# The prologue of a gated cross-attention and ternary-FFN kernel is rewritten, and its weight preparation moved

### What does this kernel compute?

```python
def _bitlinear(x, w_latent):
    scale = clip(mean(abs(w_latent), axis=1, keepdims=True), 1e-05, None)
    tern = clip(round(w_latent / scale), -1.0, 1.0)
    return x @ (tern * scale).T          # value of the straight-through form

def ffn(x):
    h = _bitlinear(x, w_fc) + gate * (x @ v.T @ fast_b.T @ u.T)
    r = maximum(h, 0.0)
    return _bitlinear(r * r, w_proj)

def xattn(x, ctx):                        # q from layernorm(x), k and v from ctx
    logits = einsum('bhqd,bhkd->bhqk', q, k) / sqrt(16)
    attn = softmax(where(mask, logits, -inf))
    return (attn @ v) @ Wo + bo

x = x + tanh(g_xattn) * xattn(layernorm(x), ctx)
x = x + tanh(g_ffn) * ffn(layernorm(x))
```

### Which lines change?

The prologue does three things in another order or manner. The first group's four projections go to banks of their own (`x_bank`), keys ahead of queries, with the query biases added on VectorE instead of ScalarE. The first group's stacks are copied whole (512 columns) rather than by halves, with half of the copies issued by SyncE and half by ScalarE. The loads of the feed-forward weights are issued after the first group's mask row, and the steps that prepare them (Sums, RowScale, Scales, Signs, OverHalf, Ternary, LowWeights) move from the prologue into the blocks of group 0 and group 1; the normalisation of group 1 (XStats, XNorm) stands before the first scores on all engines' lists, and the values of the first sequences behind them. The reciprocals of the 1024 scales are taken over 8 columns (`fc_inverse`) and spread by TensorE into a bank, instead of over 128x1024. The memset of `vals` moves from GpSimd to VectorE. In the blocks of every group, XStats moves from behind `Evict 1` to ahead of `Up 0` and XRstd to behind `Square 0`, and `SqLow 1` moves from ahead of `S1 3` to behind `AttnLow 1`.

```diff
@@ -106,21 +106,20 @@
         (0, "Turn2", 0), (0, "AttnHigh", 0), (0, "Max", 2, 1),
         (-1, "LowRank"), (-1, "LowHigh"), (0, "AttnLow", 0), (-1, "LowLow"),
         (0, "S2", 1), (0, "Exp", 1, 0), (0, "Exp", 1, 1), (1, "StackQ", 0),
-        (0, "Out", 0), (0, "OutSum", 0),
+        (0, "Out", 0), (0, "OutSum", 0), (2, "XStats"),
         (-1, "Up", 0),
-        (0, "Shift", 2), (0, "MaxRow", 2), (0, "ShiftLoad", 2), (-1, "Relu", 0), (-1, "Square", 0),
+        (0, "Shift", 2), (0, "MaxRow", 2), (0, "ShiftLoad", 2), (-1, "Relu", 0), (-1, "Square", 0), (2, "XRstd"),
         (1, "XProj", 3), (1, "Bias", 3), (1, "StackK", 0), (-1, "SqLow", 0),
-        (0, "Mix", 1, 0), (0, "Mix", 1, 1), (0, "Evict", 1), (2, "XStats"), (2, "XRstd"),
+        (0, "Mix", 1, 0), (0, "Mix", 1, 1), (0, "Evict", 1),
         (-1, "Up", 1), (-1, "Relu", 1), (-1, "Square", 1),
     ]
     block3 = [
-        (-1, "SqLow", 1),
         (0, "S1", 3),
         (0, "Turn4", 1),
         (0, "Max", 3, 0), (0, "Norm4", 1),
         (-1, "Up", 2), (-1, "Relu", 2), (-1, "Square", 2),
         (1, "XVal", 0),
-        (0, "Turn2", 1), (0, "AttnHigh", 1), (0, "Max", 3, 1), (0, "AttnLow", 1),
...
@@ -133,11 +132,23 @@
         (-1, "Up", 6), (-1, "Relu", 6), (-1, "Square", 6), (-1, "SqLow", 5),
         (1, "XVal", 1), (1, "ValSum", 1),
     ]
-    if not before:
-        block0 += [(0, "Ternary", 0)]
-        block1 += [(0, "OverHalf", 2), (0, "LowWeights", 0)]
-        block2 += [(0, "OverHalf", 3), (0, "LowWeights", 1), (0, "Ternary", 1)]
-        block3 += [(0, "LowWeights", 2)]
+    if before == 0:
+        block0 = [
+            (0, "S1", 0),
+            (0, "Max", 0, 0), (0, "XVal", 0), (0, "ValSum", 0), (0, "Max", 0, 1), (0, "XVal", 1), (0, "ValSum", 1),
+            (0, "Shift", 0), (0, "MaxRow", 0), (0, "ShiftLoad", 0),
+            (0, "XVal", 2), (0, "ValSum", 2),
+            (1, "XTurn", 0), (1, "XTHigh", 0), (1, "XTLow", 0), (1, "XTurn", 1), (1, "XTHigh", 1), (1, "XTLow", 1),
+            (0, "ResBias", 0), (2, "XLoad"),
+        ]
+        block1[5:5] = [(0, "Sums", 0)]
+        block1 += [(0, "RowScale"), (0, "Signs", 0), (0, "OverHalf", 0), (0, "OverHalf", 1)]
+        block2 += [(0, "Ternary", 0), (0, "Sums", 1), (0, "Scales"), (0, "Signs", 1)]
+        block3[2:2] = [(0, "Sums", 2)]
+        block3 += [(0, "LowWeights", 0), (0, "LowWeights", 1), (0, "OverHalf", 2), (0, "OverHalf", 3)]
+    if before == 1:
+        block0 = [(-1, "Ternary", 1)] + block0 + [(-1, "LowWeights", 2)]
+        block1 += [(-1, "LowWeights", 3)]
     return [step for block in (block0, block1, block2, block3) for step in block if -before <= step[0] <= after]
 
...
@@ -198,16 +209,15 @@
 
 def stages_before():
 
-    turns = [(0, name, half) for half in range(2) for name in ("XTurn", "XTHigh", "XTLow")]
-    values = [(0, name, b) for b in range(PAIRS) for name in ("XVal", "ValSum")]
+    turns = [(0, name, half) for name in ("XTurn", "XTHigh", "XTLow") for half in range(2)]
     project = [[(0, "XProj", m), (0, "Bias", m)] for m in range(2 * DC)]
-    return [(0, "XStats"), (0, "XRstd"), (0, "XNorm"), (0, "Weights", 0), *turns, (0, "CtxHigh"), (0, "CtxLow"),
-            (1, "XLoad"), (1, "CLoad"), (0, "Load", 0),
-            *project[0], (0, "Absolute"), (0, "Sums", 0), *project[1], (0, "RowScale"), *project[2], (0, "Inverse", 0),
-            *project[3], (0, "StackQ", 0), (0, "StackK", 0), (0, "Inverse", 1),
-            (0, "Weights", 1), (0, "Sums", 1), (0, "Inverse", 2), (0, "Scales"), (0, "Signs", 0),
-            (0, "Signs", 1), *values, (0, "Inverse", 3), (1, "XStats"), (1, "XRstd"), (0, "OverHalf", 0),
-            (0, "OverHalf", 1), (1, "XNorm")]
+    return [(0, "XStats"), (0, "XRstd"), (0, "Mask"), (0, "XNorm"), (0, "Weights", 0), (0, "CtxHigh"), (0, "CtxLow"),
+            (0, "XTurn", 0), (0, "XTurn", 1), (0, "XTHigh", 0), (0, "XTHigh", 1), (0, "XTLow", 0), (0, "XTLow", 1),
+            (1, "XLoad"), (0, "FirstMask"), (0, "FcLoads"), (0, "Gates"),
+            (0, "XProj", 2), (0, "Bias", 2), (0, "XProj", 3), (0, "Bias", 3), (0, "FirstStack", 1),
+            (0, "XProj", 0), (0, "FirstBias", 0), (0, "XProj", 1), (0, "FirstBias", 1), (0, "FirstStack", 0),
+            (1, "XStats"), (1, "XRstd"), (1, "XNorm"), (0, "Weights", 1),
+            (1, "CLoad"), (0, "Load", 0), (0, "LowLoads"), (0, "Absolute")]
 
 
...
@@ -345,6 +360,13 @@
                 return bank_score[:, b, 0:D]
             return bank_x[:, 0:D] if bank == "x" else bank_f[:, b % 2, 0:D]
 
+        mask_row = kept[0:GROUPS, 0:2, :].rearrange("p b n -> p (b n)")
+        def x_bank(g, n):
+
+            if not first_group(g):
+                return bank_x[:, :]
+            return bank_score[:, n, :] if n < 4 else bank_f[:, n - 4, :]
+
         w_in = x1_and_norm[:, :, :, :].rearrange("p a (w c) n -> p (a w) c n", c=DC)
 
...
@@ -488,6 +514,30 @@
                     sp.wait_ge(qk_biased, 2 * DC * (g + 1))
                 stack(g, half, 1, k_stack, k_stacked)
 
+            def first_mask(g):
+                sp.wait_ge(mask_written, 16)
+                sp.wait_ge(pool_consts, STACK_CONSTS)
+                sp.dma_start(k_stack[ROW_MASK:P:QUAD, :, :], scratch_mask[0:1, :].unsqueeze(1).to_broadcast([4, 4, TOK])
+                             ).then_inc(k_stacked[0], 16)
+
+            def first_stack(g, which):
+
+                tile, done = ((q_stack, q_stacked), (k_stack, k_stacked))[which]
+                sp.wait_ge(qk_biased, DC if which == 1 else 2 * DC)
+                for i in range(P // DEPTH // 2):
+                    base, slot = QUAD * (i // 2), DC * (i % 2)
+                    sp.dma_start(tile[base:base + DEPTH, slot:slot + DC, :],
+                                 qk[DEPTH * i:DEPTH * (i + 1), which, :, :]).then_inc(done[0], 16)
+
+            def fc_loads(g):
+                sp.dma_start(fc_in[:, :, :], w_fc_t.rearrange("(c p) n -> p c n", p=P)).then_inc(fc_loaded, 16)
+                sp.dma_start(pj_in[:, :, :], w_proj_t.rearrange("(c p) n -> p c n", p=P)).then_inc(fc_loaded, 16)
+
+            def low_loads(g):
...
@@ -499,29 +549,21 @@
                                  ).then_inc(w_loaded[half], 16)
 
...
+            sp.dma_start(c_in[:, :, :], ctx_t[:, 0:TOK].rearrange("(c p) t -> p c t", p=P)).then_inc(c_loaded, 16)
             for n, b in enumerate((bq, bk)):
-                sp.dma_start(bias_qk[:, n, :], b).then_inc(small_loaded, 16)
...
@@ -539,19 +581,28 @@
                 if step == 0:
                     pe.wait_ge(abs_made, 1)
                     pe.wait_ge(consts_made, 1)
...
                         mm = split_product(bank_f[:, n, :], [(ones[:, :], fc_abs[:, c, n * 512:(n + 1) * 512]) for c in range(DC)])
                     mm.then_inc(sums_made, 1)
                     return
+                if step == 2:
+
+                    pe.wait_ge(inverse_made, 1)
+                    for u in range(HC):
+                        mm = pe.matmul(bank_f[:, u // 4, (u % 4) * P:(u % 4 + 1) * P], fc_inverse[:, u:u + 1].to_broadcast([P, P]),
+                                       ident[:, :], start=True, stop=True)
...
                 pe.wait_ge(abs_made, 2)
-                split_product(bank_mix[:, 0:D], [(ones[:, :], pj_abs[:, c, :]) for c in range(HC)])
+                pe.wait_ge(row_scaled, 1)
+                split_product(bank_f[:, 0, 0:D], [(ones[:, :], pj_abs[:, c, :]) for c in range(HC)])
                 for u in range(HC):
-                    split_product(bank_mix[:, D + u:D + u + 1],
-                                  [(fc_abs[:, c, u * P:(u + 1) * P], ones[:, 0:1]) for c in range(DC)])
+                    pe.matmul(bank_f[:, 0, D + u:D + u + 1], scale_row[:, u * P:(u + 1) * P], ident[:, 0:1], start=True, stop=True)
 
                 pe.wait_ge(low_loaded, 16 * LOW_LOADS)
                 for c in range(DC):
-                    mm = pe.matmul(bank_mix[:, FV_COL + c * RANK:FV_COL + (c + 1) * RANK], v_in[:, c * P:(c + 1) * P],
+                    mm = pe.matmul(bank_f[:, 0, FV_COL + c * RANK:FV_COL + (c + 1) * RANK], v_in[:, c * P:(c + 1) * P],
                                    fb_in[:, :], start=True, stop=True)
                 mm.then_inc(sums_made, 1)
...
                                           x_in[:, 2 * half + n, c * P:(c + 1) * P], ident[:, :])
                 mm.then_inc(x_turned, 1)
 
             def x_proj(g, m):
                 which, c = m // DC, m % DC
                 hi, lo = (xt_hi, xt_lo) if which == 0 else (ct_hi, ct_lo)
+                pe.wait_ge(w_split, 1)
                 if m == 0:
                     pe.wait_ge(xt_lo_made, 2 * g + 2)
                     need(pe, vals_made, SG * g)
-                    need(pe, w_split, 1)
-                else:
+                elif not first_group(g):
                     pe.wait_ge(qk_biased, 2 * DC * g + m)
                 if m == DC:
                     pe.wait_ge(ct_hi_made, g + 1)
-                    pe.wait_ge(ct_lo_made, g + 1)
```

(121 more changed lines are left out.)

36 lines of the change are left out of this document (11 added, 25 removed).

### What did one profiled run look like?

How to read it: one execution, slowest core, us unless ns; L and a number is a source line. 1 busy time by engine, 2 the same in 40 slices (tenths; PEclk the granted TensorE clock), 3 DMA queues, 4 the chain that set the end, 5 groups by cost and what they waited for, 6 DMA issues and landing times.

```text
span 517.4 us, 13127 instructions
## 1 busy us (share of the span) xinstructions
PE 441.6 (85%) x4968; PEld 362.2 (70%) x4968; DVE 302.4 (58%) x621; ACT 253.7 (49%) x409; POOL 184.9 (36%) x205
## 2 busy tenths in 40 slices
PE   1687188667989998899899989999899999979986
PEld 0366066555767976798688868887688778857885
DVE  4065756664677545855586555655775466555544
ACT  2450033235565365735573556446653674368624
POOL 5101423412153423433342434333444143236444
PEclk9995569779999998999999997999899999999999
DMA  6810013101410241015101510042102210210001
GB/s 209 280 31 13 1 43 120 49 2 43 124 24 23 63 140 30 23 34 156 36 29 30 155 37 26 15 114 77 23 27 60 60 36 22 58 44 2 22 22 41
DMA packets 32430, 30.31 MB, mean 59 GB/s; under 512 B 6368, under 2 KB 29944, under 8 KB 32384
## 3 DMA queue, kind: packets, MB, share of 16 engines
q1 hardware_dynamic: 32384, 29.69, 20.2%
HBM read 16.80 MB, written 4.21 MB: 41 GB/s over the span
## 4 chain that ended last, share of the span: by engine, by line
PE 52%; issue 20%; DVE 11%; POOL 8%; ACT 4%; SPq 2%; DMA 1%; POOLq 0%; DVEq 0%; ACTq 0%
PE bank_x L534 7%; PE bank_f L708 7%; PE bank_score L631 6%; PE bank_f L735 4%; PE bank_mix L647 4%; PE bank_mix L534 4%; PE bank_f L736 4%; POOL square L1079 4%; PE bank_score L609 4%; DVE maxima L965 4%; ACT relu L840 2%; PE bank_f L711 2%; PE bank_mix L654 2%; PE bank_x L566 1%; PE bank_mix L660 1%
## 5 line engine op out<-in xcount | busy, mean ns | idle before, releaser
L1079 POOL TENSOR_TENSOR square<-relu 128x512 f32<-128x512 f32 (+1 forms) x72 | 72.6, 1009 | 90.1 <-ACT relu L840 87.9
L965 DVE TENSOR_REDUCE maxima<-bank_score 128x8 f32<-128x1024 f32 x64 | 77.8, 1218 | 32.8 <-PE bank_score L609 32.8
L1022 DVE TENSOR_TENSOR sq_lo<-square,sq_hi 128x512 fp32r<-128x512 f32 (+1 forms) x72 | 48.5, 678 | 51.1 <-POOL square L1079 51.0
L799 ACT ACTIVATE probs<-bank_score 128x1024 f32<-128x1024 f32 x64 | 62.0, 1022 | 21.9 <-PE bank_score L631 21.5
L840 ACT ACTIVATE relu<-bank_f,fc_scale 128x512 f32<-128x512 f32 (+1 forms) x72 | 45.4, 631 | 36.2 <-PE bank_f L711 36.1
L1085 POOL TENSOR_TENSOR kept<-y,kept 128x256 f32<-128x256 f32 x32 | 23.7, 741 | 89.7 <-DVE y L1028 89.6
L735 PE MATMUL bank_f<-pj_tern,sq_hi 128*128 128x256 f32 x200 | 50.6, 291 | 0.0
L736 PE MATMUL bank_f<-pj_tern,sq_lo 128*128 128x256 f32 x200 | 48.6, 281 | 0.0
L708 PE MATMUL bank_f<-nt_hi,fc_tern 128*128 128x512 f32 (+1 forms) x144 | 47.6, 413 | 0.0
L631 PE MATMUL bank_score<-q_stack,k_stack 18*128 18x128 f32 x1024 | 41.1, 301 | 3.4 <-DVE maxima L965 1.8
L631 PEld LDWEIGHTS bank_score<-q_stack,k_stack 18*128 18x128 f32 x1024 | 34.9, 203 | 12.6 <-issue 8.7
(11 more groups left out here) (132 smaller groups left out, 896.0 us busy)
## 6 DMA issues: line engine op xcount, KB each, us to landing
x_in<-in_x SPq DMA_DIRECT2D x8, 512.0 KB, 3.9
c_in<-in_ctx_t SPq DMA_DIRECT2D x8, 512.0 KB, 4.7
res<-in_x SPq DMA_DIRECT2D x16, 256.0 KB, 2.8
q_stack<-qk SPq DMA_DIRECT2D x128, 32.0 KB, 2.0
k_stack<-qk SPq DMA_DIRECT2D x128, 32.0 KB
out_x<-kept SPq DMA_DIRECT2D x16, 256.0 KB, 3.0
q_stack<-max_rows SPq DMA_DIRECT2D x128, 2.0 KB
fc_in<-in_w_fc_t SPq DMA_DIRECT2D x1, 1024.0 KB, 8.1
```

Source lines behind the costliest of these rows:

```text
L799: act.activation(probs[:, 8 * t:8 * (t + 1), :].rearrange("p h t -> p (h t)"), bank_score[:, 2 * t:2 * t + 2, :].rearrange("p r n -> p (r ...
L965: dve.tensor_reduce(maxima[:, b, 0:HEADS].rearrange("p (j r) -> p r j", r=QUARTERS)[:, 2 * t:2 * t + 2, :], bank_score[:, 2 * t:2 * t + 2, ...
L1022: dve.tensor_tensor(sq_lo[:, u, cols], square[:, u % 2, cols], sq_hi[:, u, cols].bitcast(F32), ALU.subtract).then_inc(sq_lo_made, 1)
L1079: pool.tensor_tensor(square[:, u % 2, cols], relu[:, u % 2, cols], relu[:, u % 2, cols], ALU.mult).then_inc(square_made, 1)
```

### What were the times without the change?

| what | value |
|---|---|
| time, median of 3 | 520.35 us |
| the profiled execution's own time | 519.18 us |
| its span on the core | 517.4 us |
| mean granted TensorE clock | 0.941 of full speed |
| TensorE busy | 441.6 us (85%) |
| VectorE busy | 302.4 us (58%) |
| ScalarE busy | 253.7 us (49%) |
| GpSimd busy | 184.9 us (36%) |
| DMA rate, mean over the span | 59 GB/s |

### What did the forecast say?

TensorE was taken to set the pace in steady groups, with waits binding the chain ahead of them. From 520.35 us, 22 for the earlier group 1 and 1 for the moved steps were subtracted: 497 us, range 487 to 508.

### What happened to the run time?

The edit saved 7.0% of the run time.

The changed kernel takes 483.57 us (median of 4 runs, 481.13 to 484.85) beside 519.97 us for the kernel before in the same series; the ratio is 0.9297, with a 95% interval of 0.9246 to 0.9347. The profiled execution took 484.59 us, with a span of 482.8 us.

A forecast was written before the change was run, and what follows sets the result against it.

The forecast's parts named there:

- the moved steps were counted as 1 us for all groups together: Steady groups: moved XStats and SqLow win at most a little of TensorE's 2.75 us idle, counted as 1 us over all groups.
- First scores near 30 us: Start of group 0: first scores can start near 30 us instead of 45.28, 15 us earlier.
- The projections: Prologue: first projection still biased near 18 us, all four near 21.5, no longer waiting for one bank or the weight sums.
- a landing of 2 us: Prologue stack copies: eight to a queue cost 5.2 us, plus about 2 us to land.
- Second pass of scores near 41 us: Group 0: second pass comes near 41 us instead of 70.03, about 29 us earlier.
- The wait of 13 us for the maxima: Group 0, between first scores and VectorE's maxima: this wait of 13 us mostly goes.
- Group 1 near 80 us: End of group 0: group 1 starts near 80 us instead of 101.77, 22 us earlier.
- 7 us for what moved into group 0: Group 0: weight preparation now among its blocks, half of it in gaps, leaves an estimated 7 us on the path.
- The way to a slower kernel: Seven groups: earlier XStats and later SqLow hold scores and squares 3.5 us each, ending near 522 us; slower given 0.04.

### Why the forecast had the direction right and the size wrong

**What the change did.** It shortened the time by 36.4 us, and it is two changes of about the same worth. The three moved steps alone, in the old kernel, took it from 519.25 to 500.29 us; the new prologue alone to 503.77, with the first scores at 30.31 us instead of 45.28 and those of group 1 at 82.22 instead of 101.77. Of the moved steps one does it all: with the step that subtracts the high part of square 1 (`SqLow 1`) alone behind the fourth sequence's maxima the kernel took 499.83 us.

**The step that failed: the moved steps were counted as 1 us for all groups together; they are worth 19 us.** The forecast reasoned that TensorE idles only 2.75 us in a steady stretch of 55, and took the moves to win nearly none of it. Two things were wrong. The idle time was neither counted once for each group nor followed to the place that makes it, one stall of 2.32 us out of the 2.75: VectorE takes its steps in the listed order, and in each group its maxima of the fourth sequence stood behind a subtraction that waits for GpSimd's square, which in turn stood behind the statistics of the group after next (`XStats`, `XRstd`). In group 4 the scores were done at 303.99 us, VectorE had been idle since 303.76 and took the maxima at 306.88, and TensorE stood 2.32 us. And the busy time was read as work: from 310.60 to 316.70 TensorE was busy without a gap at a granted clock of 0.50, 32 matmuls of the second pass taking 2.09 us instead of 1.17. The clock of that stretch stood in the same line of the profile (0.94) and wasn't priced. The interval from the fourth sequence's scores to the next group's was 13.5 to 18.1 us and became 12.48 in every group; in group 4 5.6 us were won (18.07 less 12.48), of which the stall itself is 2.3, and in all six of these intervals 19.0 us, of which the stalls themselves (five of 2.0 to 2.3 us and one of 0.8) are 11.8. In the three groups where half clock followed the stall, 13.2 us were won for 6.7 us of stall; in the three where it didn't, 5.8 us for 5.2.

The Trainium skill says in "PSUM — Partial Sum Buffer", section "Engine vs sequencer instructions", that the queues of ScalarE, VectorE and GpSimd are strict FIFO; the trace agrees, since VectorE stood idle for 2.51 us, and for 2.3 of them the fourth sequence's scores were ready for it. The Trainium skill's "TensorE: Matmul & The Clock Gate", section "Part 1: The HAM clock gate", says that half clock is the default and that activity releases it; the trace agrees in that 1.2 GHz follows a stall and 2.4 GHz comes back under work, but here a stall of the same length was followed by half clock in some groups only (a clock of 0.5 behind 308.77 us, none between 250 and 265 us, where TensorE had stood 2.31 us).

**That these statistics stood late was a part of it**: with their two steps alone moved ahead the square is made sooner, 0.82 us of the stall is left, the clock stays at 1.00, and the kernel took 507.28 us, 12.0 us of the 19.

**First scores near 30 us: measured 31.58, right by luck, as two errors cancel.** The projections were done sooner than forecast (the first bias ends at 14.36 us, not near 18, and the last at 18.72, not near 21.5), and all copies of the stacks were issued by 21.5. But a landing of 2 us was counted, and the last copy took 10.7, as it was issued while the 2 MB of feed-forward weights were being moved. With those two loads issued behind the stacks these copies landed within 3.0 us, the first scores ran at 23.92 and the kernel took 477.43 us. The Trainium skill's "DMA: Bandwidth & Descriptors", section "Queues, rings and completion order", says that SyncE and ScalarE own a ring each on the same 16 engines and that each engine goes round between them packet by packet. The trace agrees that the two queues share their engines: copies issued by ScalarE's queue, which held none of the loads, also took 6.9 to 10.7 us beside the loads, and 2.4 to 3.0 without them. How the engines take turns no run here shows.

**Second pass of scores near 41 us: measured 52.69, wrong.** The wait of 13 us for the maxima did go (they start 2.2 us behind the first scores). But ahead of the second pass TensorE's list now has three products of values, the transposes of group 1 and, from 45.82, 6.23 us of sums over the weights at mostly half clock. The forecast priced the sums but put them behind the second pass. With most of them left out the second pass came 16.9 us behind the first scores instead of 21.1, where 11 were forecast; what is left is values and transposes at a granted clock of 0.50 (31.58 to 45.82 us), with waits in between.

**Group 1 near 80 us: measured 84.76.** Behind the second pass 39 us were forecast, with 7 us for what moved into group 0, and 32.1 us passed, about the 31.7 of the kernel before. So what was given back is the later second pass, and the terms partly balance: 17.0 us were won ahead of group 1, where 22 were forecast. The forecast took nothing back behind it, but group 1 itself took 56.42 us instead of 54.49, at a mean granted clock of 0.82 instead of 0.94, and 57.37 with the new prologue alone. Which of the prologue's steps costs that was not tested. With most of the sums left out it was 52.4 us from the first scores to group 1, no less than the 51.9 and 52.1 us of two kernels that make them all, while the mean granted clock over this stretch was 0.69 instead of 0.84.

With the two measured sizes the forecast's own sum comes near: 520.35 less the 17.0 us ahead of group 1 and the 19.0 of the moved steps is 484.4, and 483.57 was measured.

**The way to a slower kernel**, that the moved steps would hold each group by 3.5 us, had the sign wrong: they freed each group by 1 to 5.6 us.

What stays open: why the clock falls behind the stall in some groups and not in others, why group 1 got longer, what each part of the new prologue is worth by itself (its banks, its split copies and the moved weight preparation were only run together), and what the sums over the weights cost: without most of them the median was 478.98 us, but the executions spread from 475.12 to 482.07, and only one of the longer ones was profiled.

### What carries over to other kernels?

Where every engine walks one list in order, look on each engine for an instruction that is ready and stands behind one that waits for a slower engine, and price it as the stall plus the lower clock that may follow, not as idle time alone. A few per cent of idle time in a steady stretch are worth their sum over all groups, and busy time is work at full speed only where the granted clock in the same line is 1.00. A copy that sets the critical path should be issued ahead of large loads that nobody needs yet; here the copies issued from a queue without loads landed no sooner than the others (6.9 to 10.7 us, and 6.6 to 7.0).

### What did the runs show of the hardware?

A stall of 2.3 us on TensorE cost up to 5.6 us, as some 6 us of work ran at 1.2 GHz behind it, but 2.5 us where the clock stayed at 2.4 GHz; stalls of 0.8 us, in six groups, cost about 1.0 us each and left the clock at 2.4 GHz. Copies of 64 KB took 6.6 to 7.0 us from issue to landing beside 2 MB of loads from the queue that held the loads, and 6.9 to 10.7 us from the other; with the loads behind them they took 2.2 to 3.0 us. With about 8 us of matmuls left out in the lightly loaded first group, TensorE's mean granted clock there was 0.69 instead of 0.82 to 0.84, and the group was no shorter than in two kernels that run them.
